# A state-space and mixture-of-experts block: the front taken two batches at a time, with the D product on TensorE and the normalisation shared with GpSimd

## The chip, the cores and the metric

The kernel runs on one core of a Trainium2 chip. The core has five engines that run side by side and wait for each other through semaphores: TensorE (PE; its weight loads are listed as PEld), VectorE (DVE), ScalarE (ACT), GpSimd (POOL) and SyncE (SP, which here only issues DMAs). The metric is the device time of one execution in microseconds. Every view below is of one profiled execution.

## The reference

Sixteen batches of 512 tokens with 256 features are normalised and go through a linear state-space layer and a routed expert layer; both results are added to the input.

```python
xn = layernorm(x)                                   # (16, 512, 256), eps 1e-5
Bu = einsum('bld,nd->bln', xn, B_w)                 # 64 states
h[t] = sigmoid(log_lambda) * h[t-1] + Bu[t]         # the causal convolution, as a recurrence
y = einsum('bln,dn->bld', h, C_w) + D * xn
num = einsum('bsd,ed->bse', xn, waff)               # 8 experts
aff = num / (norm(xn) * norm(waff) + 1e-9)
cap = clip(floor(512 * sigmoid(mean(aff) - thr)), 4, 512)
mask = (expert is argmax of the token) & (rank of the token for that expert in its batch < cap)
moe = sum over e of gelu((xn * mask_e) @ W1_e + b1_e) @ W2_e + b2_e
out = x + y + moe
```

## The kernel before, in words

**Two stages.** The *front* normalises every batch, computes states, the sum x + y and the router's numerators, and splits the expert weights into two 16-bit parts. The *expert stage* gathers tokens in 39 tiles of 256 rows, multiplies them with their expert's weights (lines 836 to 862) and scatters the results. Between the two lies a *passage*: affinities, a search for the capacity threshold, and the places of the tokens.

**Layout.** A batch lies as 128 partitions with 4 token rows of 256 features each (Q = 4, D = 256, K = 2 halves of 128 features). `every_q(x, q)` takes every fourth column of a tile, the 128 tokens that are row q of their partition. All front products are in 32-bit floats, and each of them shows in the trace as two weight loads and two matmuls.

**One batch of the front, in the order of the engines.** DVE takes moments (`moments`, `variance`, L926 to L935); ACT takes the root and DVE the refined reciprocal (`rstd_of`, L943 to L947); ACT writes the normalised rows (`normal`, L525); PE transposes them (`turn`, L675, eight products); ACT copies them out (`turned`, L533) into one of two tiles `xnt`; PE multiplies with B and the router's weights together, 72 columns (`states_in`, L693); DVE runs the recurrence along the 512 tokens (`states`, L953), in which the eight router columns pass with a factor of zero; PE transposes those eight back (`routed`, L699) and multiplies the states with C (`states_out`, L707, four products whose stationary operand is `every_q` of the states); DVE adds the result to x + D xn (`add_y`, L959). x + D xn is made by POOL in two passes of four instructions per batch (L394, L398).

**Weights beside it.** For each of the first twelve of sixteen weight units ACT sums the magnitudes (`weight_sum`, L538), PE spreads the sums (`bound`, L721), DVE makes a power-of-two scale (`scale_from`), ACT writes the high part (`high_part`, L544) and DVE the low part (`low_part`, L982). A unit's `weight_sum` stands on ACT in one batch's turn, and its `bound` on PE one batch later.

**What sets the order.** Every engine's program is written out by hand; there is no scheduler. An engine takes its instructions in their order, so a wait holds all that stands behind it. The loop over the 16 batches on PE is: `turn(b + 1)`, `states_in(b)`, `routed(b - 1)`, `states_out(b - 1)`, `bound`. In the passage PE runs `zero_row` (L750, what an expert gives for a masked token) between the steps that others wait for; L761 are the transposes of the affinities, with which the passage's chain begins, and L780 and L781 the counts per expert.

## Time and profile before

| | |
|---|---|
| time, median of 3 runs (lowest to highest) | 648.92 us (647.56 to 649.32) |
| the profiled execution's own time | 647.61 us |
| its span, first to last instruction | 645.9 us |
| PE, DVE, POOL, ACT busy over the span | 91%, 77%, 71%, 53% |
| granted TensorE clock, mean | 0.951 of 2.4 GHz |
| HBM read and written | 50.64 MB, 27.00 MB |

The span minus the own time is 1.7 us and lies outside the instructions. Times inside the trace count from the first instruction. A busy share is an average over three stages with different limits, so the views below are taken by stage. A granted clock of 1.00 is the level of 2.4 GHz, 0.50 that of 1.2 GHz; other values are means over a stretch.

### The profile page before, as it was taken

Reading aid. Unit: us, or ns where it says so; the run is one execution under the profiler, and the core shown is the slowest. Engines: PE = TensorE matmul, PEld = TensorE weight load, DVE = VectorE, ACT = ScalarE, POOL = GpSimd, SP = SyncE. Lnnn points to the kernel's source line nnn. Section 1 sums busy time; section 2 is a strip of 40 time slices with the busy share of each in tenths; the row PEclk is TensorE's granted clock in tenths of the full one; section 3 lists DMA queues with packets and bytes.
Section 4 is the critical chain, followed back from the end, with each engine's and each line's share of the span. In section 5 each row is a group of like instructions: output and inputs, shape, how many; then the busy total and the mean of one; then the engine's idle time right before and its main releaser. Section 6 shows DMA issues by size and latency. Waiting matters only on the chain.

```text
span 645.9 us, 15995 instructions
## 1 busy us (share of the span) xinstructions
PE 586.8 (91%) x4597; PEld 496.1 (77%) x4598; DVE 500.3 (77%) x971; ACT 339.8 (53%) x637; POOL 460.1 (71%) x629
## 2 busy tenths in 40 slices
PE   2988878898679989978999999999999999999994
PEld 1655555666567879867898989898998989898983
DVE  5789989798999699669778676767676777767673
ACT  4877859755867926534535353535353444444440
POOL 1999987940068626888788888887778777878463
PEclk9988869897897999989999999999999999999998
DMA  8994776628310214342212222222112112211100
GB/s 312 411 371 150 247 254 186 225 110 261 130 43 17 60 30 155 130 132 59 83 58 81 64 66 81 64 71 73 55 47 70 57 44 73 73 45 29 49 30 2
DMA packets 33587, 72.63 MB, mean 112 GB/s; under 512 B 6519, under 2 KB 19088, under 8 KB 33552
## 3 DMA queue, kind: packets, MB, share of 16 engines
q1 hardware_dynamic: 21488, 46.67, 20.5%
q0 software_dynamic: 11232, 25.20, 12.8%
q10 hardware_dynamic: 832, 0.31, 0.2%
q8 instruction: 19, 0.31, 0.2%
q14 instruction: 16, 0.13, 0.1%
HBM read 50.64 MB, written 27.00 MB: 120 GB/s over the span
## 4 chain that ended last, share of the span: by engine, by line
PE 61%; DVE 19%; issue 8%; ACT 6%; POOL 4%; DMA 1%; DVEq 0%; ACTq 0%; POOLq 0%; SPq 0%
PE ps_bu L860 9%; PE ps_bu L861 9%; PE ps_bu L862 9%; PE ps_t L836 4%; PE ps_t L838 4%; PE ps_t L837 4%; PE ps_y L837 4%; PE ps_y L838 4%; PE ps_y L836 4%; ACT area L525 2%; PE ps_y L707 2%; PE ps_bu L693 2%; PE ps_t L675 2%; POOL out L452 2%; DVE wsum L991 1%
## 5 line engine op out<-in xcount | busy, mean ns | idle before, releaser
L860 PE MATMUL ps_bu<-area,ring 128*128 x624 | 170.1, 273 | 1.9 <-issue 1.8
L861 PE MATMUL ps_bu<-area,ring 128*128 x624 | 170.1, 273 | 0.0
L862 PE MATMUL ps_bu<-area,ring 128*128 x624 | 170.1, 273 | 0.0
L1295 DVE SCALAR_TENSOR_TENSOR ring<-ring,h_scale 128x512 f16<-128x512 f32 x156 | 117.8, 755 | 5.5
L638 ACT ACTIVATE ring<-ps_t,b1t,inv_in 128x256 f32<-128x256 f32 x156 | 79.4, 561 | 56.4 <-PE ps_t L838 46.0
L452 POOL DMA_INDIRECT out<-ring,idx_b x78 | 93.0, 1193 | 18.3 <-issue 13.4
L437 POOL DMA_INDIRECT work<-xn_rows,idx_x x78 | 86.7, 1112 | 26.2 <-issue 21.1
L462 POOL DMA_INDIRECT work<-base_rows,idx_b x78 | 90.9, 1165 | 18.0 <-issue 15.2
L1304 DVE SCALAR_TENSOR_TENSOR ring<-ps_bu,inv_out,work 128x256 f32<-128x256 f32 x78 | 34.1, 479 | 77.5 <-PE ps_bu L862 75.8
L638 ACT ACTIVATE ring<-ps_y,b1t,inv_in 128x256 f32<-128x256 f32 x156 | 79.4, 562 | 21.7 <-PE ps_y L838 21.1
L836 PE MATMUL ps_t<-work,area 128*128 128x256 f16 x312 | 87.0, 279 | 2.4 <-issue 2.2
L838 PE MATMUL ps_t<-work,area 128*128 128x256 f16 x312 | 87.0, 279 | 0.0
L837 PE MATMUL ps_t<-work,area 128*128 128x256 f16 x312 | 87.0, 279 | 0.0
L385 POOL TENSOR_TENSOR small<-ones 128x1 f32<-128x1 f32 x156 | 46.4, 297 | 55.6 <-DVE ring L1319 23.7
L836 PE MATMUL ps_y<-work,area 128*128 128x256 f16 x312 | 85.2, 273 | 0.0
L837 PE MATMUL ps_y<-work,area 128*128 128x256 f16 x312 | 85.2, 273 | 0.0
L838 PE MATMUL ps_y<-work,area 128*128 128x256 f16 x312 | 85.2, 273 | 0.0
L1292 DVE TENSOR_SCALAR ring<-ring,h_scale 128x512 f16<-128x512 f32 x156 | 79.3, 509 | 2.1 <-issue 0.3
L394 POOL TENSOR_TENSOR work<-area,d_bc 128x256 f32<-128x256 f32 x64 | 59.2, 957 | 20.9 <-DMA thr_bc<-L_ffn_affinity_threshold 12.0
L860 PEld LDWEIGHTS ps_bu<-area,ring 128*128 128x128 f16 x624 | 61.0, 98 | 9.4 <-issue 2.4
L861 PEld LDWEIGHTS ps_bu<-area,ring 128*128 128x128 f16 x624 | 61.0, 98 | 7.2
L862 PEld LDWEIGHTS ps_bu<-area,ring 128*128 128x128 f16 x624 | 61.0, 98 | 7.0
(272 smaller groups left out, 1075.4 us busy)
## 6 DMA issues: line engine op xcount, KB each, us to landing
ring<-L_ffn_W SPq DMA_DIRECT2D x14, 1024.0 KB, 6.5
xn_rows<-area SPq DMA_DIRECT2D x8, 1024.0 KB, 8.7
base_rows<-area SPq DMA_DIRECT2D x8, 1024.0 KB, 6.9
area<-L_attn_u SPq DMA_DIRECT2D x7, 1024.0 KB, 18.5
work<-L_ffn_W SPq DMA_DIRECT2D x4, 1024.0 KB, 6.1
area<-L_ffn_W SPq DMA_DIRECT2D x2, 1024.0 KB, 6.3
work<-xn_rows,idx_x POOLq DMA_INDIRECT x78, 2.8
work<-base_rows,idx_b POOLq DMA_INDIRECT x78
```

The costliest lines, as they stand in the source:

```text
L437: g.indirect_dma_start(out=xg[r % 2][:, h * D:(h + 1) * D], out_offset=None, in_=xn_dram, in_offset=bass.IndirectOffsetOnAxis(ap=idx_x[:, ...
L452: g.indirect_dma_start(out=out_rows, out_offset=bass.IndirectOffsetOnAxis(ap=idx_b[:, 2 * ro + h:2 * ro + h + 1], axis=0), in_=og[ro % 2][ ...
L462: g.indirect_dma_start(out=bg[rb % 2][:, h * D:(h + 1) * D], out_offset=None, in_=base_dram, in_offset=bass.IndirectOffsetOnAxis(ap=idx_b[ ...
L638: ins = a.activation(h32[:, c * W:(c + 1) * W], ps_h[qt][:, c % CQ * W:(c % CQ + 1) * W], ACT.Gelu, bias=b1t[:, bass.ds(e * C + c, 1)], sc ...
L836: t.matmul(dst, wh, xhi[p][:, k, :], start=(k == 0), stop=False)
L837: t.matmul(dst, wh, xlo[p][:, k, :], start=False, stop=False)
L838: last = t.matmul(dst, wl, xhi[p][:, k, :], start=False, stop=(k == K - 1))
L860: t.matmul(dst, hh, wh, start=(c == 0), stop=False)
L861: t.matmul(dst, hh, wl, start=False, stop=False)
L862: last = t.matmul(dst, hl, wh, start=False, stop=(c == C - 1))
L1292: v.tensor_scalar(hhi[p][:, cs], h32[:, cs], h_scale[:, bass.ds(e, 1)], None, ALU.mult).then_inc(s["f_hhi"], 1)
L1295: v.scalar_tensor_tensor(out=hlo[p][:, cs], in0=h32[:, cs], scalar=h_scale[:, bass.ds(e, 1)], in1=hhi[p][:, cs], op0=ALU.mult, op1=ALU.sub ...
```

## The change

Two batches form a pair, and the front's loop runs over 8 pairs.

- **Statistics.** DVE keeps only the moments. Mean, variance, the power of -0.5 and two refinement steps for a pair are `deviations` on POOL, 19 instructions of 128x8. ACT writes rows 0 and 1 of each batch, POOL rows 2 and 3 (four instructions per pair); PE's `turn` waits for both.
- **States.** `states_in` puts the two batches' 64 states on partitions 0 to 63 and 64 to 127, with four products of 64 columns; one recurrence of 128 partitions serves both. C is laid on both halves of the partitions.
- **Router.** The numerators no longer pass through the recurrence: `routed` multiplies the transposed rows with the router's 8 columns directly, 16 products per pair, each with a stationary operand `every_q(xnt)` of 128x128.
- **D.** POOL's two passes are gone. `states_out` adds, onto the C product in PSUM, the transposed rows times a diagonal of D: 16 products per pair, again with `every_q(xnt)` as the stationary operand and 128 moving columns. `states_out` is cut into halves r = 0 and 1, on either side of `states_in`, and `add_y` follows in the same halves.
- **Weights.** Scales are made for two units at once; both `weight_sum` of a turn stand on ACT behind the copies of the turn's last transposes, and PE's `bound` of the same two at the end of the same turn.
- **Buffers.** `xnt` has four tiles; the homes of the rows and of x + y in `area` are dealt out anew (`XN_AT`, `BASE_AT`), and SP's stores and weight loads follow the pairs. In the passage the C and D products of the last pair and `zero_row(0)` to `zero_row(2)` stand behind the affinities' transposes.

Line numbers of the changed file differ: there `turn` is L699, `states_in` L720, `routed` L730, the C product L742, the D product L747, `bound` L761.

```diff
+            def deviations(i):
+
+                c = slice(2 * i * Q, (2 * i + 2) * Q)
+                st = stats[:, 12 * i * Q:12 * (i + 1) * Q].rearrange("p (t m) -> p t m", m=6)
+                r_, v_, n_, d_, m_ = rstd[:, c], ve[:, c], newt[:, c], sq_d[:, c], sum_d[:, c]
+                pool.wait_ge(s["st_ok"], i + 1)
+                g.tensor_tensor(mean2[:, c], st[:, :, 1], st[:, :, 4], ALU.add)
+                g.tensor_tensor(m_, st[:, :, 2], st[:, :, 5], ALU.add)
+                link(g.tensor_tensor(d_, st[:, :, 1], st[:, :, 4], ALU.subtract))
+                g.tensor_scalar(m_, m_, 1.0 / D, None, ALU.mult)
+                link(g.tensor_tensor(d_, d_, d_, ALU.mult))
+                link(g.tensor_scalar(d_, d_, 0.25, None, ALU.mult))
+                link(g.tensor_tensor(var[:, c], m_, d_, ALU.add))
+                link(g.tensor_scalar(v_, var[:, c], EPS, None, ALU.add))
+                link(g.tensor_tensor(r_, v_, minus_half.to_broadcast([P, 2 * Q]), ALU.pow))
+                for _ in range(2):
+                    link(g.tensor_tensor(n_, r_, r_, ALU.mult))
+                    link(g.tensor_tensor(n_, n_, v_, ALU.mult))
+                    link(g.tensor_scalar(n_, n_, -0.5, 1.5, ALU.mult, ALU.add))
+                    link(g.tensor_tensor(r_, n_, r_, ALU.mult))
+                link(g.tensor_tensor(n_, mean2[:, c], r_, ALU.mult))
+                g.tensor_scalar(nmr[:, c], n_, -0.5, None, ALU.mult).then_inc(s["rstd_ok"], 1)
+                pool.wait_ge(s["rstd_ok"], i + 1)
...
+            for i in range(PAIRS):
+                deviations(i)
+                for b in (2 * i, 2 * i + 1):
+
+                    for q in (2, 3):
+                        t, cols = b * Q + q, slice(q * D, (q + 1) * D)
+                        last = g.tensor_scalar(xn_(b)[:, cols], xu_(b)[:, cols], rstd[:, t:t + 1], nmr[:, t:t + 1],
+                                               ALU.mult, ALU.add)
+                    last.then_inc(s["xq_ok"], 1)
...
             def turned(b):
+
+                wait(act, s["y_ok"], b // 2 * 2 - 2)
+                wait(act, s["num_ok"], b // 2 - 1)
                 for k in range(K):
                     act.wait_ge(s["xt_ok"], K * b + k + 1)
-                    wait(act, s["bu_ok"], b - 1)
-                    a.copy(xnt[b % 2][:, k, :], ps_t[:, k * S:(k + 1) * S]).then_inc(s["xt_out"], 1)
+                    a.copy(xnt[b % 4][:, k, :], ps_t[:, k * S:(k + 1) * S]).then_inc(s["xt_out"], 1)
...
+            for i in range(PAIRS - 1):
+
+                if i + 2 < PAIRS:
+                    normal(2 * i + 4)
+                    normal(2 * i + 5)
+                if i >= 2:
+                    for n in (2 * i - 4, 2 * i - 3):
+                        high_part(n, raw_at(n))
+                if i == 6:
+                    act.wait_ge(s["xnorm_ok"], 1)
+                    a.activation(sq0, xnorm, ACT.Sqrt).then_inc(s["xroot_ok"], 1)
+                turned(2 * i + 2)
+                turned(2 * i + 3)
+                if i == 0:
                     act.wait_ge(s["b1_ok"], 1)
                     a.activation(small[:, 0:E], ps_g[:, 0:E], ACT.Sqrt).then_inc(s["act_const"], 1)
                     a.activation(gelu_b[:, :], b1t[:, :], ACT.Gelu).then_inc(s["gelu_ok"], 1)
-                if b == 13:
-                    act.wait_ge(s["xnorm_ok"], 1)
-                    a.activation(sq0, xnorm, ACT.Sqrt).then_inc(s["xroot_ok"], 1)
-                if b in HIGHS:
-                    high_part(HIGHS.index(b), raw_at(HIGHS.index(b)))
-                if b in SUMS:
-                    weight_sum(SUMS.index(b))
+                else:
+                    weight_sum(2 * i - 2)
+                    weight_sum(2 * i - 1)
...
-            def states_in(b):
-                pe.wait_ge(s["xt_out"], K * (b + 1))
-                wait(pe, s["scan_ok"], b - 1)
+            turn(1)
+
+            def states_in(i):
+
+                pe.wait_ge(s["xt_out"], K * (2 * i + 2))
+                wait(pe, s["scan_ok"], i - 1)
                 for k in range(K):
-                    last = t.matmul(ps_bu[b % 2][0:NE, :], bwk[:, k, :], xnt[b % 2][:, k, :], start=(k == 0), stop=(k == K - 1))
+                    for h in range(2):
+                        last = t.matmul(ps_bu[i % 2][h * N:(h + 1) * N, :], bwk[:, k, 0:N], xnt[(2 * i + h) % 4][:, k, :],
+                                        start=(k == 0), stop=(k == K - 1))
                 last.then_inc(s["bu_ok"], 1)
 
-            def routed(b):
-                pe.wait_ge(s["scan_ok"], b + 1)
-                for q in range(Q):
-                    last = t.transpose(ps_num[:, q * P + b * E:q * P + (b + 1) * E], every_q(hs[b % 2][N:NE, :], q),
-                                       ident[N:NE, N:NE])
+            def routed(i):
+
+                pe.wait_ge(s["xt_out"], K * (2 * i + 2))
+                for b in (2 * i, 2 * i + 1):
+                    for q in range(Q):
+                        for k in range(K):
+                            last = t.matmul(ps_num[:, q * P + b * E:q * P + (b + 1) * E], every_q(xnt[b % 4][:, k, :], q),
+                                            bwk[:, k, N:NE], start=(k == 0), stop=(k == K - 1))
                 last.then_inc(s["num_ok"], 1)
 
-            def states_out(b):
-                pe.wait_ge(s["scan_ok"], b + 1)
-                wait(pe, s["base_ok"], b)
-                for q in range(Q):
-                    last = t.matmul(ps_y[:, q * D:(q + 1) * D], every_q(hs[b % 2][0:N, :], q), ct[0:N, :],
-                                    start=True, stop=True)
+            def states_out(i, r):
+
+                pe.wait_ge(s["scan_ok"], i + 1)
+                pe.wait_ge(s["diag_ok"], 1)
+                wait(pe, s["base_ok"], 2 * i + r)
+                for n in range(2):
+                    q = 2 * r + n
+                    for h in range(2):
+                        t.matmul(ps_y[:, h * 2 * D + n * D:h * 2 * D + (n + 1) * D], every_q(hs[i % 2][h * N:(h + 1) * N, :], q),
+                                 ct[h * N:(h + 1) * N, :], start=True, stop=False)
+                    for h in range(2):
+                        for k in range(K):
+                            at = h * 2 * D + n * D + k * P
+                            last = t.matmul(ps_y[:, at:at + P], every_q(xnt[(2 * i + h) % 4][:, k, :], q), diag_k[:, k, :],
+                                            start=False, stop=(k == K - 1))
                 last.then_inc(s["y_ok"], 1)
...
-            for b in range(B):
-                if b + 1 < B:
-                    turn(b + 1)
-                states_in(b)
-                if b == 0:
+            for i in range(PAIRS - 1):
+                if i > 0:
+                    states_out(i - 1, 0)
+                states_in(i)
+                if i == 0:
                     constants()
-                if b > 0:
-                    routed(b - 1)
-                    if b < B - 1:
-                        states_out(b - 1)
-                if b - 1 in SUMS:
-                    n = SUMS.index(b - 1)
-                    pe.wait_ge(s["wsum_ok"], n + 1)
+                else:
+                    states_out(i - 1, 1)
+                turn(2 * i + 2)
+                routed(i)
+                turn(2 * i + 3)
+                if i > 0:
+
+                    pe.wait_ge(s["wsum_ok"], 2 * i)
                     pe.wait_ge(s["dve_const"], 2)
-                    wait(pe, s["wscale_ok"], n)
-                    bound(n, ps_g[:, 0:P]).then_inc(s["bound_ok"], 1)
+                    wait(pe, s["wscale_ok"], i - 1)
+                    for n in range(2):
+                        last = bound(2 * i - 2 + n, ps_g[:, n * P:(n + 1) * P])
+                    last.then_inc(s["bound_ok"], 1)
+            routed(PAIRS - 1)
+            states_out(PAIRS - 2, 0)
+            states_in(PAIRS - 1)
+            states_out(PAIRS - 2, 1)
...
-            zero_row(0)
-            zero_row(1)
-            routed(B - 1)
             pe.wait_ge(s["aff_ok"], 1)
             pe.wait_ge(s["xt_out"], K * B)
             for q in range(Q):
@@ -762,7 +807,9 @@
             last.then_inc(s["rows_t"], 1)
             pe.wait_ge(s["affsum_ok"], 1)
             t.matmul(ps_num[:, AFF_AT:AFF_AT + 1], ones[:], small[:, 16:17], start=True, stop=True).then_inc(s["aff_t"], 1)
-            states_out(B - 2)
+            zero_row(0)
+            states_out(PAIRS - 1, 0)
+            zero_row(1)
             zero_row(2)
...
+            def states(i):
+                dve.wait_ge(s["bu_ok"], i + 1)
+                wait(dve, s["y_ok"], 2 * i - 2)
+                v.tensor_tensor_scan(hs[i % 2], lam_c.to_broadcast([P, S]), ps_bu[i % 2][:, :], 0.0,
                                      ALU.mult, ALU.add).then_inc(s["scan_ok"], 1)
 
-            def add_y(b):
-                dve.wait_ge(s["y_ok"], b + 1)
-                dve.wait_ge(s["dx_ok"], 2 * b + 2)
-                v.tensor_tensor(xu_(b), ps_y[:, :], xu_(b), ALU.add).then_inc(s["base_ok"], 1)
+            def add_y(i, r):
+
+                dve.wait_ge(s["y_ok"], 2 * i + r + 1)
+                for h in range(2):
+                    x = xu_(2 * i + h)[:, r * 2 * D:(r + 1) * 2 * D]
+                    last = v.tensor_tensor(x, ps_y[:, h * 2 * D:(h + 1) * 2 * D], x, ALU.add)
+                last.then_inc(s["base_ok"], 1)
```

On PE, a batch in the middle of the front before (`ps_t` transposes, `ps_bu` states, `ps_num` router, `ps_y` outputs, `ps_g` bounds; the shapes are output sizes):

```order
L675 MATMUL ps_t<-ident,area 128x128 x8
L693 MATMUL ps_bu<-work,bwt 72x512 x2
L699 MATMUL ps_num<-ident,work 128x8 x4
L707 MATMUL ps_y<-ct,work 128x256 x4
L721 MATMUL ps_g<-ident,wsum 128x128
```

And a pair in the middle of the front now, from its `states_in` to its `bound`; the four rows L742 and L747 stand once more ahead of L720, for the half r = 0:

```order
L720 MATMUL ps_bu<-work,bwt 64x512 x4
L742 MATMUL ps_y<-ct,work 128x256 x2
L747 MATMUL ps_y<-diag,work 128x128 x4
L742 MATMUL ps_y<-ct,work 128x256 x2
L747 MATMUL ps_y<-diag,work 128x128 x4
L699 MATMUL ps_t<-ident,area 128x128 x8
L730 MATMUL ps_num<-bwt,work 128x8 x16
L699 MATMUL ps_t<-ident,area 128x128 x8
L761 MATMUL ps_g<-ident,wsum 128x128 x2
```

Per pair PE had 16 transposes, 4 products for the states, 8 small transposes, 8 C products and 2 bounds; it now has 16, 4, 16 router products, 8 C products, 16 D products and 2 bounds.

On ACT, one pair's turn now (L541 normalises the pair after next, L562 high parts, L551 copies of the transposes, L556 magnitude sums):

```order
L541 ACTIVATE area<-area,work,rstd 128x256 x4
L562 ACTIVATE area<-ring,scale_w 128x2048 x2
L551 COPY work<-ps_t 128x512 x4
L556 ACTIVATE work,wsum<-ring 128x2048 x2
L541 ACTIVATE area<-area,work,rstd 128x256 x4
```

Both sums moved behind the copies of the transposes that PE makes last before `bound`.

On PE in the passage, before, from the affinities' transposes to the counts (L780, L781):

```order
L761 MATMUL ps_t<-ident,work 128x128 x4
L764 MATMUL ps_num<-small,ones 128x1
L707 MATMUL ps_y<-ct,work 128x256 x4
L750 MATMUL ps_g<-ring,gelu_b 128x256 x8
L780 MATMUL ps_bu<-rc,tri 128x8
L781 MATMUL ps_bu<-rc,ones 128x8
```

And now, where L806 are those transposes and L827 and L828 the counts:

```order
L806 MATMUL ps_t<-ident,work 128x128 x4
L809 MATMUL ps_num<-small,ones 128x1
L798 MATMUL ps_t<-ring,gelu_b 128x256 x8
L742 MATMUL ps_y<-ct,work 128x256 x2
L747 MATMUL ps_y<-diag,work 128x128 x4
L742 MATMUL ps_y<-ct,work 128x256 x2
L747 MATMUL ps_y<-diag,work 128x128 x4
L798 MATMUL ps_t<-ring,gelu_b 128x256 x8
L798 MATMUL ps_g<-ring,gelu_b 128x256 x8
L827 MATMUL ps_bu<-rc,tri 128x8
L828 MATMUL ps_bu<-rc,ones 128x8
```

Three zero rows and half of the last pair's outputs now stand ahead of the counts, where one zero row and one batch's outputs stood.

## Rows read from the trace of the kernel before

**Rows 1.** Stages: length; PE, PEld, DVE, ACT, POOL busy; clock, DMA share, GB/s.

```profile
20.00:146.00 126.00, 108.90 (x409) 73.87 (x407) 113.25 (x254) 93.32 (x133) 106.80 (x123) 0.85 0.66 238
146.00:208.00 62.00, 49.49 (x292) 40.50 (x293) 58.82 (x98) 43.07 (x114) 25.03 (x35) 0.86 0.36 115
```

**Rows 2.** Line L953: count, duration ns min/median/max, first and last start.

```profile
L953 DVE TENSOR_TENSOR_SCAN work<-lam,ps_bu x16: 1191/1204/1217, 21.2 to 145.0; 72x512 f32<-72x512 f32 x16
```

**Rows 3.** Timeline of PE, one batch's turn at full clock: start, us, what.

```profile
116.14 0.64 PE L699 MATMUL ps_num<-ident,work 8*128 8x8 f32 x4
116.72 2.23 PE L707 MATMUL ps_y<-ct,work 64*128 64x256 f32 x8
118.88 0.49 PE L721 MATMUL ps_g<-ident,wsum 128*128 128x128 f32 x2
119.21 1.04 PE L675 MATMUL ps_t<-ident,area 128*128 128x128 f32 x8
120.08 1.88 PE L693 MATMUL ps_bu<-work,bwt 128*72 128x512 f32 x4
121.89 0.28 PE L699 MATMUL ps_num<-ident,work 8*128 8x8 f32 x1
```

**Rows 4.** Lines L707 (116.6 to 118.9), L716, L750, L796, L761: loads and products.

```profile
L707 PEld LDWEIGHTS ps_y<-ct,work x8: 305/326/326, 116.7 to 118.3; 64*128 64x128 f32 x8
...
L716 PEld LDWEIGHTS ps_g<-ring,ones x4: 186/190/192, 21.3 to 21.6; 128*128 128x128 f32 x4
...
L750 PE MATMUL ps_t<-ring,gelu_b x32: 379/379/382, 138.3 to 145.0; 128*128 128x256 f32 x32
...
L796 PEld LDWEIGHTS ps_num<-ident,work x4: 196/209/212, 230.6 to 231.0; 128*128 128x128 f32 x4
...
L761 PEld LDWEIGHTS ps_t<-ident,work x4: 138/140/141, 147.7 to 148.0; 128*128 128x128 f32 x4
```

**Rows 5.** Stretches around one fall of the clock, and L707 at low clock (148.7 to 152.2).

```profile
60.50:63.90 3.40, 1.38 (x7) 1.32 (x8) 3.33 (x5) 0.00 (x0) 3.32 (x4) 1.00 0.43 127
...
67.30:70.70 3.40, 3.29 (x10) 2.24 (x11) 3.40 (x3) 3.40 (x3) 3.26 (x2) 0.50 0.73 295
70.70:74.10 3.40, 3.40 (x14) 2.45 (x13) 3.33 (x15) 3.37 (x8) 3.32 (x6) 0.99 0.92 240
...
L707 PEld LDWEIGHTS ps_y<-ct,work x8: 306/333/333, 148.7 to 151.3; 64*128 64x128 f32 x8
L707 PE MATMUL ps_y<-ct,work x8: 587/631/631, 148.7 to 151.7; 64*128 64x256 f32 x8
```

**Rows 6.** Groups on ACT by line, 20 to 146: count, busy us, mean ns, idle before.

```profile
L538 ACT ACTIVATE work<-ring 128x2048 f16<-128x2048 f32 x12 | 22.7, 1896 | 0.0
L533 ACT COPY work<-ps_t 128x512 f32<-128x512 f32 x28 | 14.9, 575 | 2.2 <-PE ps_t L675 2.2
L538 ACT ACTIVATION_READ_ACCUMULATOR work<-ring 128x1 f32 x12 | 2.3, 188 | 0.0
```

**Rows 7.** Groups on DVE by line, 20 to 146.

```profile
L933 DVE BATCH_NORM_AGGREGATE work<-work 128x2 f32<-128x6 f32 x48 | 3.9, 153 | 0.2
```

**Rows 8.** Groups on POOL by line, 146 to the end.

```profile
L385 POOL TENSOR_TENSOR small<-ones 128x1 f32<-128x1 f32 x156 | 46.4, 297 | 55.6 <-DVE ring L1319 23.7 <-PE ps_num L820 19.0 <-POOL idx_x L433 4.5
...
L405 POOL TENSOR_SCALAR work<-work,small 128x512 f32<-128x512 f32 x1 | 0.9, 867 | 0.0
```

**Rows 9.** Timeline of PE in the passage.

```profile
147.68 0.66 PE L761 MATMUL ps_t<-ident,work 128*128 128x128 f32 x4 [0.78 <-DVE work L1092]
...
148.74 3.59 PE L707 MATMUL ps_y<-ct,work 64*128 64x256 f32 x8
152.26 5.59 PE L750 MATMUL ps_g<-ring,gelu_b 128*128 128x256 f32 x16
157.69 0.17 PE L780 MATMUL ps_bu<-rc,tri 128*128 128x8 f16 x1
```

**Rows 10.** The chain that ended last, its first rows: start, us, what.

```profile
5.90 1.42 DVE work L926 x4
```

More of the change, by code:

```diff
@@ L311, in _ @@
             xn_store(0)
+            xn_store(1)
             sp.wait_ge(s["pe_const"], 2)
@@ L1055, in denominators @@
                 link(v.tensor_scalar(den, den, 1e-9, None, ALU.add))
-                weight_scales(SUMS.index(B - 2))
                 link(v.reciprocal(rden, den))
             order, first = small[:, 40:48], small[:, 81:85]
-            for b in range(B):
-                if b > 1:
-                    add_y(b - 2)
-                if b % 2 == 0 and b // 2 + 1 < PAIRS:
-                    rstd_of(b // 2 + 1)
-                if b + 4 < B:
-                    last = moments(b + 4)
-                    if b % 2 == 1:
-                        link(last)
-                        variance((b + 3) // 2)
-                if b == 13:
+            for i in range(PAIRS - 1):
+                if i > 0:
+                    add_y(i - 1, 0)
+                if i >= 2:
+                    weight_scales(i - 2)
+                states(i)
+                if i > 0:
+                    add_y(i - 1, 1)
+                if i == 0:
+                    setup()
+                if i + 3 < PAIRS:
+                    moments(2 * i + 6)
+                    moments(2 * i + 7)
+                if i == 0:
+                    w_norms()
+                if i == 4:
+                    dve.wait_ge(s["bmax_in"], 16)
+                    v.tensor_reduce(bmax[:, E:2 * E], b1_all.rearrange("a (p e) -> a e p", e=E), AX.X, ALU.max).then_inc(s["bmax_used"], 1)
+                if i == 5:
                     link(v.memset(cnt[:, 0:1], 0.0))
@@ L1098, in _ @@
             link(v.tensor_reduce(best, te(pick), AX.X, ALU.max))
+            add_y(PAIRS - 2, 0)
+            states(PAIRS - 1)
+            add_y(PAIRS - 2, 1)
+            weight_scales(UNIT_PAIRS - 1)
             dve.wait_ge(s["rows_ok"], 1)
@@ L1160, in _ @@
             link(v.tensor_copy(low16, both(lo_i)))
-            add_y(B - 1)
+            add_y(PAIRS - 1, 1)
             dve.wait_ge(s["consts"], 2)
```

243 lines of the change are left out of this document (96 added, 147 removed).

## The prediction

> **What bounds the kernel now.** I read the busy time by stage first. The expert stage, the last 438 us, isn't touched. In the front's loop no engine is full: over 126 us DVE is busy 113, PE 109, POOL 107, ACT 93 [rows 1]. It is a ring of short waits, and its pace is best read from the recurrence, which runs once per batch: 16 starts from 21.2 to 145.0 are 8.25 us per batch, 16.5 us per pair [rows 2]. The passage begins with the affinities' transposes at 147.7 [rows 9]. So the question is what a pair costs on each engine after the change, and whether the dearest engine stays below 16.5 us.
>
> **PE, piece by piece, at full clock.** Start to start within one batch [rows 3]: small router transposes 0.58, C products 2.16, a bound 0.33, eight transposes 0.87, the states' products 1.81. Per batch 5.75, per pair 11.5 us, so PE had 5 us to spare in each pair.
>
> The new products all have one thing in common with the C products: their stationary operand is every fourth column of a tile. What does such a load cost? Eight loads of L707 start within 1.6 us of each other, 0.23 us apart; four loads of L716, whose 128 columns lie side by side, start 0.10 apart [rows 4]. The L707 products have 256 moving columns, and such products alone (L750: 31 steps from 138.3 to 145.0) come 0.216 apart, so L707 could be bound by products and not by loads. But the durations speak for the load: 326 ns against 190 for the same 128 columns, 136 more, and 0.10 + 0.136 = 0.24. The same stands in the transposes, where only the step differs: L796, which reads every fourth column, loads in 209 ns, L761 in 140 [rows 4]. I take 0.23 us for a load of this kind, and 0.11 (L716, rounded up) as the lower bound. No row shows such a load under a short product.
>
> Each 32-bit product shows as two loads and two matmuls. Per pair:
>
> - `routed`: 16 products, 32 loads of 0.23: 7.4 us. The eight moving columns hide none of it. Before: 1.2.
> - D: 16 products, 32 loads: 7.4 us, new (128 moving columns need half of 0.216, less than the load).
> - C: 16 loads of 0.23: 3.7, as before.
> - Transposes 1.7, states' products 3.6, bounds 0.7, as before.
> - Changes between 64-row, 64-column and full tiles: the C group takes 2.16 where 8 x 0.23 is 1.84, so 0.3 for a change [rows 3]. C and D alternate, which makes 8 changes, `states_in` 2 more: 3.0.
>
> Sum 27.5 us. Two things can lower it. The two batches' C products stand on different halves of the rows, and the states' products on different halves of the columns; if the halves ran side by side, half of 3.7 + 3.6 is saved. No row shows two tiles at once; the nearest is L707 alone, and the bounds are 0 and 3.65. I take the middle, 1.8. The Trainium skill says in TensorEngine Tiling (Array Packing), Key Properties, that different tiles can load and multiply in parallel, and that a change of the tiling mode drains the engine: the change's 0.3 us agrees, and by the first half the sum would be 1.8 lower.
>
> **The wait for the sums.** PE's `bound` now waits for magnitude sums that ACT starts only after copying the transposes that PE has just made. From the end of `turn` that is one copy, 0.6, and two sums of 1.90 + 0.19 [rows 6]: 4.8 us in each turn from the second on, with nothing on PE to cover it; behind `bound` queue the next pair's C and D products. Before, a sum had a whole batch of cover.
>
> **The clock.** PE fell to 1.2 GHz after a stretch with 1.38 us of work in 3.4 and came back after it had been busy 3.29 of 3.40 at that level [rows 5]. Each turn now has 7.4 us of eight-column products and then 4.8 us of idle time, so I expect a fall in each. The strided loads lose little by it (333 ns against 326), the C products go from 0.23 to 0.43 (8 from 148.7 to 151.7) [rows 5]; products bound by their columns take twice as long. If the low level lasts from the second `turn` to the end of `states_in`: 0.9 + 0.3 + 8 x 0.2 + 3.6 = 6.4. Bounds 0 and, with all of the pair at the low level, 9.3. I take 4.5, nearer the 6.4, since the waits come in every turn.
>
> A turn is then 27.5 + 4.8 - 1.8 + 4.5 = 35.0 us.
>
> **The other engines stay below.** DVE: 113.25 of 126 us is 14.8 per pair; it loses 8 aggregates of 153 ns [rows 7], one recurrence of 1.2 [rows 2] and the roots. Its `add_y` waits for PE. ACT halves `normal`. POOL: 19 small instructions, 0.30 each by L385, for which I allow 0.4 with the wait between; four of 128x256, at most 0.87 each by L405, which is twice as long [rows 8]; with 1 us for the power that is about 11, for which no row shows a price. SP's stores and loads have 35 us per pair, ample.
>
> **The start.** The second moments end at 7.3 [rows 10]. With the roots on POOL two pairs take until 7.3 + 2 x 11 = 29. Then come transposes, `routed` and transposes of the first turn, 9.2: it ends at 38.
>
> **The sum.** Six turns of 35.0 from 38: 248. After the loop PE has `routed` 7.4, both output halves 13.5 with their changes, `states_in` 4.2: 25, with side-by-side saving and low clock set against each other. The affinities' transposes start at 273 instead of 147.7: +125.3. In the passage the counts came 10.0 us after them [rows 9]; now 1.1 to L707's old place, three zero rows of 16 x 0.216 and half of a pair's outputs, 6.75, stand ahead: 18.2, so +8.2. The rest is unchanged. The profiled execution's own 647.6 (its span of 645.9 and 1.7 around it; 1.3 below the median) gives 647.6 + 125.3 + 8.2 = **781 us**. With full clock and the halves wholly side by side each of 7 turns is 6.35 shorter: 737. With all of the front and the zero rows at the low level, 4.8 x 7 + 10 longer: 825.
>
> **Rivals.**
>
> *The load is cheap.* A load of every fourth column costs what L716's does, and L707 was bound by its 256 columns. Then 64 loads per pair save 0.12 each, 7.7, in seven turns 54, and 2 in the passage: 725. For it: 0.23 lies so near 0.216. Against: the 136 ns in two kinds of load. Chance 0.17. The Trainium skill, in TensorE: Matmul & The Clock Gate, LDWEIGHTS (loading the stationary operand), gives a load's time by its columns alone, about 107 ns for 128; L716 agrees, L707's and L796's durations don't, and by that rule this rival would be the result.
>
> *PE isn't the bound (the other side).* If D and `routed` fitted into PE's idle time, the relieved DVE would set the pace: 14.8 - 1.2 - 1.2 = 12.4 per pair, 4.1 less, 29 in seven turns, and 8.2 lost in the passage: 627. This decides only where PE's turn is under 16.5: without D and `routed`, with all savings, it is 27.5 - 14.8 - 3.65 + 4.8 = 13.9, so the 64 loads would have 2.6 us, 0.04 each. Even L716 takes 0.10. Chance 0.04.
>
> *POOL's roots.* The power or the small instructions are slow. At 0.87 for each of 23 instructions POOL needs 20 us per pair and the power could take 15 before POOL is the bound; with a power of 25 a pair costs 45, eight make 360, and `routed` and the tail follow: about 880. For it: L405's 0.87, if a small one took as long; against: L385 at 0.30 [rows 8]. Chance 0.06.
>
> *The forecast*, PE bound by strided loads and the new wait: 0.73, its own range 737 to 825.
>
> **Range and chances.** 720 to 825 takes in the forecast's bounds and most of the cheap-load case. Faster or slower by 0.3%, about 2 us, is what a measurement of this kernel can tell from no change. Only the second rival is faster: 0.04; within 0.3%: 0.01; slower: 0.95.
>
> **What would show it.** In the new profile: `routed`'s 32 loads start 0.23 apart and a group takes 7.4 us; L747 the same; before `bound` PE is idle about 4.8 us, released by ACT's sum; recurrences come 35 us apart; the affinities' transposes start near 273; the counts 18 us later; the expert stage is as before. Wrong it would be if the loads came 0.11 apart, if tiles overlapped so that C and the states' products took half, if PE waited for POOL's rows, or if the clock stayed at 2.4 GHz through `states_in`.

## The result, and the profile after

The changed kernel takes 744.21 us (median of 4 runs, 741.88 to 744.97) against 649.12 for the kernel before, run beside it: a ratio of 1.146, 95% interval 1.143 to 1.150. That is slower, as forecast, and 37 us less slow than the forecast of 781. The profiled execution took 744.97 us; its span is 743.2.

One turn of PE, from the states' products of one pair to those of the next (timeline; compare [rows 3], which is a batch and not a pair):

```profile
103.70 1.94 PE L720 MATMUL ps_bu<-work,bwt 128*64 128x512 f32 x8
105.57 0.84 PE L742 MATMUL ps_y<-ct,work 64*128 64x256 f32 x4
106.34 2.13 PE L747 MATMUL ps_y<-diag,work 128*128 128x128 f32 x8
108.41 0.84 PE L742 MATMUL ps_y<-ct,work 64*128 64x256 f32 x4
109.18 2.13 PE L747 MATMUL ps_y<-diag,work 128*128 128x128 f32 x8
111.15 1.04 PE L699 MATMUL ps_t<-ident,area 128*128 128x128 f32 x8
112.02 7.53 PE L730 MATMUL ps_num<-bwt,work 128*128 128x8 f32 x32
119.40 1.95 PE L699 MATMUL ps_t<-ident,area 128*128 128x128 f32 x8
126.02 1.22 PE L761 MATMUL ps_g<-ident,wsum 128*128 128x128 f32 x4 [4.67 <-ACT work L556]
127.18 1.25 PE L742 MATMUL ps_y<-ct,work 64*128 64x256 f32 x4
128.35 2.23 PE L747 MATMUL ps_y<-diag,work 128*128 128x128 f32 x8
130.52 1.25 PE L742 MATMUL ps_y<-ct,work 64*128 64x256 f32 x4
131.69 2.13 PE L747 MATMUL ps_y<-diag,work 128*128 128x128 f32 x8
133.76 1.94 PE L720 MATMUL ps_bu<-work,bwt 128*64 128x512 f32 x8
```

Read it by starts: 30.06 us for a pair (133.76 - 103.70), where the kernel before took 16.5 [rows 2]. `routed` fills 7.38 of it, four groups of D 2.06 to 2.17 each, and between 121.35 and 126.02 PE stands still and is released by ACT's sum (L556).

Three views more: the recurrence, the loads of one `routed` and one group of states' products, by line (durations ns, first and last start); the waits of PE and the longest of DVE from 20 to 240 us (total, times, longest); and the stretches of that turn by granted clock (length; busy time of PE, PEld, DVE, ACT, POOL; clock, DMA share, GB/s):

```profile
L980 DVE TENSOR_TENSOR_SCAN work<-lam,ps_bu x8: 1220/1220/1222, 25.0 to 232.3; 128x512 f32<-128x512 f32 x8
L730 PEld LDWEIGHTS ps_num<-bwt,work x32: 308/330/330, 111.9 to 119.1; 128*128 128x128 f32 x32
L720 PE MATMUL ps_bu<-work,bwt x8: 592/592/644, 103.7 to 105.0; 128*64 128x512 f32 x8
```

```profile
PE ps_g L761 <- ACT work L556: 28.0, 6, 4.7
PE ps_bu L720 <- ACT work L551: 0.8, 1, 0.8
DVE area L988 <- PE ps_y L747: 108.1, 14, 18.2
```

```profile
102.00:115.50 13.50, 13.50 (x64) 11.42 (x63) 7.57 (x19) 4.97 (x4) 0.16 (x1) 1.00 0.15 59
115.50:132.60 17.10, 12.43 (x50) 10.32 (x49) 4.27 (x2) 7.15 (x10) 11.48 (x23) 0.50 0.53 200
132.60:146.20 13.60, 13.60 (x65) 11.52 (x64) 8.22 (x19) 4.97 (x4) 0.71 (x4) 1.00 0.20 78
```

The loads of `routed` start (119.1 - 111.9) / 31 = 0.23 us apart, as forecast from [rows 4]. PE is busy whenever it doesn't wait for ACT, and DVE is idle more than half of the time. PE runs at 1.2 GHz (clock 0.50) from the middle of `routed` until just before the next states' products.

The passage and the first product of the expert stage (timeline of PE, to set against [rows 9]; the last row is the same place in the kernel before):

```profile
237.76 0.60 PE L806 MATMUL ps_t<-ident,work 128*128 128x128 f32 x4
...
247.55 3.62 PE L798 MATMUL ps_t<-ring,gelu_b 128*128 128x256 f32 x16
251.00 3.62 PE L798 MATMUL ps_g<-ring,gelu_b 128*128 128x256 f32 x16
254.46 0.17 PE L827 MATMUL ps_bu<-rc,tri 128*128 128x8 f16 x1
...
293.43 0.39 PE L883 MATMUL ps_t<-work,area 128*128 128x256 f16 x1 [2.90 <-issue]
```

```profile
194.73 0.39 PE L836 MATMUL ps_t<-work,area 128*128 128x256 f16 x1 [1.97 <-issue]
```

The affinities' transposes (L806) come 90 us later than in [rows 9], the counts (L827) 16.7 us behind them. The expert stage begins at 293.4 instead of 194.7, 98.7 later, and then takes as long as before (449.8 against 451.2).

### The profile page after: what moved, and what is told of

Its sections match the earlier page's. It is cut to its first block, busy times and chain, and to the rows that moved or that the text cites. A ratio compares the mean times of both kernels' runs of the same rounds, so it can differ in the third digit from the quotient of the medians.

```text
span 743.2 us, 16704 instructions
## 1 busy us (share of the span) xinstructions
PE 673.5 (91%) x5045; PEld 589.5 (79%) x5046; DVE 464.4 (62%) x840; ACT 324.3 (44%) x596; POOL 421.2 (57%) x686
## 4 chain that ended last, share of the span: by engine, by line
PE 77%; DVE 6%; ACT 5%; issue 5%; POOL 5%; DMA 2%; DVEq 0%; ACTq 0%; POOLq 0%; SPq 0%
PE ps_y L747 8%; PE ps_num L730 8%; PE ps_bu L909 7%; PE ps_bu L907 7%; PE ps_bu L908 7%; PE ps_t L883 4%; PE ps_t L884 4%; PE ps_t L885 4%; PE ps_y L885 4%; PE ps_y L883 4%; PE ps_y L884 4%; PE ps_y L742 4%; PE ps_t L699 3%; ACT work L556 3%; PE ps_bu L720 2%
## 5 line engine op out<-in xcount | busy, mean ns | idle before, releaser
L472 POOL DMA_INDIRECT out<-ring,idx_b x78 | 95.0, 1218 | 18.3 <-issue 13.4
L482 POOL DMA_INDIRECT work<-base_rows,idx_b x78 | 89.4, 1146 | 18.0 <-issue 15.2
L457 POOL DMA_INDIRECT work<-xn_rows,idx_x x78 | 82.8, 1061 | 26.8 <-issue 21.6
L883 PE MATMUL ps_t<-work,area 128*128 128x256 f16 x312 | 86.0, 276 | 3.5 <-issue 3.5
L988 DVE TENSOR_TENSOR area<-ps_y,area 128x512 f32<-128x512 f32 x32 | 20.6, 686 | 108.6 <-PE ps_y L747 108.6
L884 PE MATMUL ps_t<-work,area 128*128 128x256 f16 x312 | 85.9, 275 | 0.0
L885 PE MATMUL ps_t<-work,area 128*128 128x256 f16 x312 | 85.8, 275 | 0.0
L382 POOL TENSOR_TENSOR small<-ones 128x1 f32<-128x1 f32 x156 | 49.7, 319 | 61.7 <-DVE ring L1354 23.7
L747 PEld LDWEIGHTS ps_y<-diag,work 128*128 128x128 f32 x256 | 62.2, 327 | 11.4 <-issue 11.4
L747 PE MATMUL ps_y<-diag,work 128*128 128x128 f32 x256 | 68.8, 419 | 0.0
L907 PEld LDWEIGHTS ps_bu<-area,ring 128*128 128x128 f16 x624 | 61.1, 98 | 8.6 <-issue 1.6
```

Of the source, the lines that this page charges most:

```text
L457: g.indirect_dma_start(out=xg[r % 2][:, h * D:(h + 1) * D], out_offset=None, in_=xn_dram, in_offset=bass.IndirectOffsetOnAxis(ap=idx_x[:, ...
L472: g.indirect_dma_start(out=out_rows, out_offset=bass.IndirectOffsetOnAxis(ap=idx_b[:, 2 * ro + h:2 * ro + h + 1], axis=0), in_=og[ro % 2][ ...
L482: g.indirect_dma_start(out=bg[rb % 2][:, h * D:(h + 1) * D], out_offset=None, in_=base_dram, in_offset=bass.IndirectOffsetOnAxis(ap=idx_b[ ...
L747: last = t.matmul(ps_y[:, at:at + P], every_q(xnt[(2 * i + h) % 4][:, k, :], q), diag_k[:, k, :], start=False, stop=(k == K - 1))
L883: t.matmul(dst, wh, xhi[p][:, k, :], start=(k == 0), stop=False)
L884: t.matmul(dst, wh, xlo[p][:, k, :], start=False, stop=False)
```

## The experiments

The theory after the result: PE sets the pace; 64 strided loads per pair and the wait for ACT's sums are the cost, and the fall of the clock adds to both. The rivals: the loads are bound by something else; the wait only moves; POOL's roots set the pace; the products of two halves of the array don't run side by side. "Pace" below is the mean distance of the recurrences from the second to the seventh, in us; times are medians.

| run | us | ratio to before (95%) | pace |
|---|---|---|---|
| changed kernel | 744.2 | 1.146 (1.143 to 1.150) | 29.9 |
| e1 rows side by side | 707.0 | 1.090 (1.086 to 1.094) | 24.5 |
| e2 late bounds | 712.0 | 1.098 (1.094 to 1.102) | 24.1 |
| e3 early counts | 739.3 | 1.139 (1.135 to 1.142) | 29.9 |
| e4 longer roots | 758.1 | 1.169 (1.164 to 1.173) | 30.0 |
| e5 = e1 + e2 + e3 | 669.2 | 1.032 (1.030 to 1.035) | 18.7 |
| e6 without D | 685.3 | 1.057 (1.054 to 1.060) | 22.2 |
| e7 one half after the other | 743.1 | 1.146 (1.143 to 1.149) | 29.9 |
| e8 wait filled | 737.5 | 1.137 (1.134 to 1.140) | 28.7 |
| e9 = e5, other stride | 657.3 | 1.012 (1.010 to 1.014) | 16.9 |
| e10 = e9, early passage | 653.2 | 1.006 (1.005 to 1.007) | 17.0 |
| e11 = e10, router spread | 653.9 | 1.006 (1.004 to 1.009) | 16.7 |
| e12 = e11, tail spread | 653.4 | 1.006 (1.004 to 1.008) | 16.9 |

**e1: the strided loads.**

```diff
-last = t.transpose(every_q(ps_t[:, k * S:(k + 1) * S], q),
+last = t.transpose(ps_t[:, k * S + q * P:k * S + (q + 1) * P],
...
-every_q(xnt[b % 4][:, k, :], q)                    # routed, and D alike
+xnt[b % 4][:, k, q * P:(q + 1) * P]
...
-bwk[:, k, 0:N], xnt[(2 * i + h) % 4][:, k, :],
+bwk[:, k, 0:N], xnt[(2 * i + h) % 4][:, k, :].rearrange("n (q p) -> n p q", q=Q),
```

> The transposes write each of the four token rows side by side, so the stationary operands of the router's and of D's products (64 loads in a turn) are 128 neighbouring columns instead of every fourth; the states' products read their moving operand in the old order, the C products keep every fourth column. Theory (strided loads are the dear part): a load falls from 0.233 us to about 0.11, a turn from 29.6 to about 21.7 us; 256 router loads and 224 of D stand ahead of the affinities' transposes and 32 of D behind, 512 x 0.123 = 63 us, so about 682 us. Rival (the wait before the bounds and the low clock are what costs, and the loads are bound by something else): the 64 loads keep their 0.23, 735 to 745 us. Between them: the loads get cheaper but run at 1.2 GHz for half of the turn, where they take about 0.21, which halves the gain: about 713 us.

37 us less, and the loads did what the theory said (the states' products, a group of D and `routed`, all at full clock, timeline of e1):

```profile
114.78 3.79 PE L720 MATMUL ps_bu<-work,bwt 128*64 128x512 f32 x8
...
121.13 1.16 PE L748 MATMUL ps_y<-diag,work 128*128 128x128 f32 x8
...
123.00 3.64 PE L731 MATMUL ps_num<-bwt,work 128*128 128x8 f32 x32
```

`routed` fell from 7.53 to 3.64 us, 0.11 per load, and a group of D from 2.13 to 1.16. That the load was the price, and not the product, is shown: the moving operands are the same. But 63 us were expected. The states' products, which now read their moving operand with a step, went from 1.94 to 3.79. The expectation had no term for that; eight times 1.85 is 15 us of the 26 that are missing, and e9 tests it. For the rest the low clock is the likely cause, as the case between the two expected: a group of D behind the wait, at 110.74, still takes 2.07 us. No run takes this part by itself.

**e2: the wait.** `bound` with its waits moves behind the next turn's first half.

```diff
                 if i > 0:
                     states_out(i - 1, 0)
+                if i > 1:
+                    bounds(i - 1)
                 states_in(i)
...
                 turn(2 * i + 3)
-                if i > 0:
...
```

> The bounds of a turn's two weight units stand behind the first output half of the next turn, so that PE no longer waits for ACT's sums. Theory (the wait is dead time, and brings the fall of the clock): 6 x 4.7 = 28 us less, and if the clock then stays at 2.4 GHz another 6 x 2.4 = 14 us less: 703 to 717 us. Rival (the wait only moves: PE waits as long for rows, copies or sums a little later): less than 10 us, 735 to 745.

32 us less, in the expected range: PE has no idle time left in the loop. Two stretches of e2, one turn together (columns as above):

```profile
64.45:81.52 17.07, 17.07 (x82) 14.64 (x81) 9.21 (x19) 8.75 (x10) 1.84 (x2) 1.00 0.22 87
81.52:88.35 6.83, 6.83 (x29) 5.87 (x29) 2.65 (x2) 3.07 (x4) 6.14 (x12) 0.50 1.00 365
```

The low clock shrinks from 17.1 to 6.8 us of a turn, but it doesn't go, although PE is busy all the time: the clock falls 5.1 us into `routed`, so the fall doesn't need the wait.

**e3: the counts.** `zero_row(1)` and `zero_row(2)` move from ahead of the counts to behind them.

> In the passage two zero rows, which stood ahead of the counts, move behind them. Theory (the counts wait for PE, not for DVE): DVE has the ranks ready 9.5 us after the affinities' transposes, the counts came 16.7 after them, so about 7 us less: 736 to 739 us. Rival (the passage's chain is DVE's or ACT's search, and the counts have slack): no change, 743 to 746 us.

4.9 us less, somewhat under the 6.9 that the counts gained: they come at 247.6, 9.8 us behind the transposes (10.0 before the change [rows 9]), and the expert stage starts 5.8 us earlier. The counts did wait for PE.

**e4: POOL.**

```diff
-                for _ in range(2):
+                for _ in range(6):
```

> Six refinement steps of the root instead of two: 16 more small instructions on POOL for each pair, about 0.3 us each, 4.8 us per pair. Theory (POOL's roots matter only ahead of the first turn): two pairs' delay at the start, 5 to 10 us, and none later since a pair then takes POOL 14 us of a turn's 29.6: 749 to 755 us. Rival (POOL sets the pace of the pairs): 8 x 4.8 = 38 us, about 783 us.

13.9 us more. The first recurrence comes 4.5 us later, the second 12.0, and every later one 11.9 to 12.4: the delay arises at the start, and none in the loop. The mechanism is the theory's; its size was too small, since three pairs' roots (3 x 16 x 0.28 = 13.4) stand ahead of the first turn's end and not two: PE's second transposes in that turn wait 5.6 us more for ACT's copies (L551), and on ACT `normal` of the third pair, which waits for its roots, stands ahead of them. That wait in e4:

```profile
47.92 1.94 PE L699 MATMUL ps_t<-ident,area 128*128 128x128 f32 x8 [5.56 <-ACT work L551]
```

POOL in the changed kernel, groups by line up to 130 us (count, busy, mean ns, idle before):

```profile
L417 POOL TENSOR_SCALAR area<-area,rstd,work 128x256 f32<-128x256 f32 x28 | 15.3, 559 | 0.7
L401 POOL TENSOR_TENSOR rstd<-work,small 128x8 f32<-128x8 f32 x7 | 11.7, 1667 | 0.6
L394 POOL TENSOR_TENSOR work<-work 128x8 f32<-128x8 f32 x7 | 5.6, 805 | 0.0
...
L405 POOL TENSOR_SCALAR work<-work 128x8 f32<-128x8 f32 x14 | 2.8, 202 | 1.2
```

The power takes 1.67 us and a small instruction 0.2; the mean of 0.8 for L394 comes from two pairs in which it took 2.30 (see the last section).

**e5: the three edits together.**

> The three edits together: rows side by side in the transposed tile, the bounds behind the next turn's first output half, the counts ahead of two zero rows. Theory (loads, wait and clock are all there is): a turn of 24.1 us, as it is with the late bounds, loses 64 x 0.122 = 7.8 us and comes to 16.3; six turns from the second recurrence at about 43 us, a tail of 20 and the counts 9.7 us after the affinities' transposes give 645 to 655 us, level with the kernel before; with the low clock still in a quarter of each turn about 665. Rival (another engine or a wait sets the pace below 20 us a turn): 675 us or more.

669 us and not 645 to 655, a pace of 18.7 and not 16.3. PE waits only 1.2 us between 60 and 140 us, so nothing else sets the pace: PE's own pieces are longer than the sum had them. Two rows of e5 show which:

```profile
98.76 3.78 PE L720 MATMUL ps_bu<-work,bwt 128*64 128x512 f32 x8
...
149.93 7.00 PE L731 MATMUL ps_num<-bwt,work 128*128 128x8 f32 x32 [0.68 <-ACT work L551]
```

The states' products are as long as in e1, at full clock too. And behind the loop `routed` at 1.2 GHz takes twice its 3.64: a load of neighbouring columns pays for the low clock, where the strided one hardly did (333 against 326 ns in [rows 4, 5]).

**e6: D's price.** The D products are left out of `states_out`.

> The D products are left out, so the output lacks D times xn; nothing else is changed. Theory (a D product costs its two strided loads): 32 x 0.233 = 7.5 us in each of eight pairs, 60 us, and up to 1.5 us per pair for the tile changes that go with them: 672 to 685 us. Rival (D lies beside other work, or the low clock takes the gain back): less than 40 us, over 705.

58.9 us less, at the upper edge of the theory's range; the output of this kernel lacks D times xn. The pace falls by 7.7 us, the 7.5 of 32 loads and little more: D costs what its loads cost, and nothing hides it. It is the larger part of the 95 us lost.

**e7: the halves of the array.**

```diff
-                for k in range(K):
-                    for h in range(2):
+                for h in range(2):
+                    for k in range(K):
                         last = t.matmul(ps_bu[i % 2][h * N:(h + 1) * N, :], bwk[:, k, 0:N], ...
```

> In the states' products the two batches no longer alternate: first both halves of the features of one batch, then of the other, so that successive products stand in the same half of the columns. Theory (products in two halves run side by side, and that is why a pair's states' products take 1.9 us): they then take 3 to 3.6 us, 1.1 to 1.7 us more in each of eight pairs: 753 to 758 us. Rival (they are short because a product of 64 columns is cheap): no change, 742 to 746 us.

No change, and yet not the rival's reason. One group of e7:

```profile
L720 PE MATMUL ps_bu<-work,bwt x8: 592/592/643, 101.6 to 102.9; 128*64 128x512 f32 x8
```

Eight matmuls start within 1.3 us. In the kernel before four matmuls of 512 moving columns took 1.88 from the first start to the last end, 0.43 apart [rows 3]. In this group of e7 the starts come in pairs, 13 to 14 ns within a pair, and the pairs are 0.43 to 0.48 apart: each matmul keeps its length, and two run at once. So it is not that a product of 64 columns is cheap, and the program's order within the group doesn't matter. The theory's condition (that they must alternate) fell; side by side they are. The Trainium skill says in TensorEngine Tiling (Array Packing), Key Properties, that different tiles can multiply in parallel; the pairs agree.

**e8: the wait filled.**

```diff
+                    for _ in range(5):
+                        t.matmul(ps_g[:, 2 * P:2 * P + D], ident[:], ct[:, :], start=True, stop=True)
                     pe.wait_ge(s["wsum_ok"], 2 * i)
```

> In the wait ahead of the bounds PE multiplies five times the identity with C into an unused part of PSUM, 2.2 us at 2.4 GHz and 4.3 at 1.2, which fits into the wait of 4.7; the results are not used. Theory (the idle time keeps the clock low behind it): bounds and the first C products then run at 2.4 GHz, 1.5 us less in each of six turns: about 735 us. Rival (the clock falls in the eight-column products and comes back with its own delay, whatever stands in the wait): no change, 742 to 747 us.

6.7 us less with more work on PE. In e8:

```profile
117.28 4.19 PE L779 MATMUL ps_g<-ct,ident 128*128 128x256 f32 x10
122.15 0.71 PE L761 MATMUL ps_g<-ident,wsum 128*128 128x128 f32 x4 [0.69 <-ACT work L556]
122.80 0.84 PE L742 MATMUL ps_y<-ct,work 64*128 64x256 f32 x4
```

Bounds and C products run at full level behind it (0.71 and 0.84 instead of 1.22 and 1.25): what the idle time had cost through the clock is 1.2 us of a turn (29.9 - 28.7), a little under the 1.5 expected.

**e9: which access with a step is dear.** As e5, but the step stands where PE writes.

```diff
-ps_bu[i % 2][h * N:(h + 1) * N, :]
+ps_bu[i % 2][h * N:(h + 1) * N, :].rearrange("n (p q) -> n q p", q=Q)
...
-xnt[(2 * i + h) % 4][:, k, :].rearrange("n (q p) -> n p q", q=Q)
+xnt[(2 * i + h) % 4][:, k, :].rearrange("n (q p) -> n q p", q=Q)
```

> As the run with the three edits, but the token order is restored where PE writes the states' products (every fourth column of PSUM), and their moving operand is read side by side again. Theory (reading the moving operand with a step made those products 1.86 us dearer per pair, 3.79 instead of 1.93): they come back to 1.9 to 2.0 us, eight times 1.86 is 15 us less: about 654 us; a turn then has 16.4 us. Rival (the products are long because of the tile halves or the clock, or ACT's sums set the pace at 18.2 us): 664 to 670 us.

11.9 us less than e5. In e9 the products are back at their length:

```profile
110.17 1.94 PE L720 MATMUL ps_bu<-work,bwt 128*64 128x512 f32 x8
```

The pace is 16.9 instead of the 16.4 worked out; part of the turns still have 1.2 GHz for 3.4 to 6.8 us.

**e10, e11, e12: towards a version that beats the kernel before.** e10 transposes the affinities ahead of the last states' products and makes ranks and counts earlier; e11 cuts `routed` into two groups of eight products (16 matmuls each), the second behind the next turn's first half; e12 does that behind the loop too.

> As the run before it in this list, with a new order behind the loop: PE transposes the affinities ahead of the last pair's states' products and makes the counts right behind the last pair-but-one's outputs, and DVE makes the ranks ahead of the last recurrence. Theory (the passage's chain goes through the ranks, which need the affinities alone, and PE's queue held them up): transposes 8 us and counts up to 10 us earlier, of which DVE's own queue gives back a part: 5 to 8 us less, 646 to 650 us, level with the kernel before. Rival (the search on ACT or DVE's own work sets the end of the passage): less than 2 us, 652 to 656.

> As the run with the early passage, but the router's products of a pair's second batch stand between the next turn's first output half and its bounds instead of behind the first batch's, so that 16 short products stand in a row and not 32; behind the loop all that are left come together. Theory (the run of eight-column products brings the fall of the clock, and what stands behind it pays): the low stretches of 3.4 to 6.8 us in the loop go, about 1.5 us each in some four turns: 646 to 649 us. Rival (the short products lower the clock wherever they stand, or ACT's sums then end last): 652 to 655 us.

> As the run before it in this list, and behind the loop too the last pair-but-one's first output half stands between the last pair's two groups of router products. Theory (as above): the low stretch of 13.7 us behind the loop, in which 32 router products took 7.0 instead of 3.5 us, goes or halves, 3 to 5 us more than the run before it gains: 642 to 646 us, below the kernel before. Rival (the affinities, which now wait for those outputs, hold up the passage by as much): no gain over the run before it.

e10 gained 4.1 us, short of the 5 to 8. Its counts come 9.6 us earlier than in e9 (158.8 against 168.4), but the expert stage only 2.6 (203.0 against 205.6): behind the counts another chain now ends last, as its rival had it in part. In e11 that chain goes through DVE's sums of the last pair's outputs (L996), which wait for PE; no run takes it apart. e11 and e12 gained nothing over e10, though e11 has the theory's mechanism: two of its turns take 15.0 us each, at full level (stretches by clock, as above; the last one shows that DMA traffic alone doesn't bring the clock down):

```profile
39.80:84.20 44.40, 41.54 (x300) 33.60 (x300) 27.31 (x52) 25.84 (x34) 23.35 (x54) 1.00 0.56 212
84.20:91.00 6.80, 5.99 (x24) 4.44 (x24) 3.05 (x2) 5.66 (x8) 6.22 (x10) 0.50 0.97 354
67.00:72.00 5.00, 5.00 (x39) 4.26 (x36) 5.00 (x5) 4.89 (x6) 4.22 (x2) 1.00 1.01 366
```

Then PE waits, and the chain behind that wait is another one (timelines of DVE, POOL, ACT and PE of e11):

```profile
67.61 4.60 DVE L1020 SCALAR_TENSOR_TENSOR area<-ring,scale_w,area 128x2048 f16<-128x2048 f32 x2
67.78 2.23 POOL L393 TENSOR_TENSOR work<-work 128x8 f32<-128x8 f32 x1 [6.16 <-DVE work L981]
69.98 2.30 POOL L394 TENSOR_TENSOR work<-work 128x8 f32<-128x8 f32 x1
72.24 0.21 POOL L395 TENSOR_TENSOR work<-work 128x8 f32<-128x8 f32 x1
78.54 2.08 ACT L541 ACTIVATE area<-area,work,rstd 128x256 f32<-128x256 f32 x4 [6.55 <-POOL work L408]
80.52 3.88 ACT L562 ACTIVATE area<-ring,scale_w 128x2048 f16<-128x2048 f32 x2
84.30 1.04 ACT L551 COPY work<-ps_t 128x512 f32<-128x512 f32 x2
85.01 1.94 PE L699 MATMUL ps_t<-ident,area 128*128 128x128 f32 x8 [3.67 <-ACT work L551]
```

POOL waits for DVE's moments, ACT for POOL's roots, and PE for ACT's copies, which stand on ACT behind `normal` and two `high_part`. Two of POOL's instructions take 2.2 and 2.3 us there instead of 0.2, 4.1 us more together and thus more than PE's wait of 3.67; by these rows (an estimate, not run) most of the wait would be gone without it. This turn takes 21.4 us and the two behind it 16.4 and 15.8: a ring of short waits, as before the change, not PE alone. In e12 the low stretches behind the loop last 10.2 and 3.4 us, together as long as e10's 13.6, so they didn't go. No version of this front beat the kernel before; the best are 0.6% slower.

## Why the prediction was right, and where its size was off

**Right.** PE is the bound, from loads of every fourth column: 0.233 us apart under products of eight columns, 7.38 for `routed`, the same spacing for D. e1 shows the load as the cause and e6 the price of D. The wait for the sums was forecast at 4.8 and is 4.67 in each of six turns (28.0 us in all). POOL's roots count only ahead of the first turn (e4).

**Luck.** The first turn ended at 38 as forecast, but by two errors: its transposes started at 27.0 and not at 29, since the roots cost 8.9 us per pair and not 11, and the turn's three steps took 10.9 and not 9.2, since both groups of transposes took twice their length (1.74 and 1.88 from start to start against 0.87). The passage lost 8.6 us to the first product of the expert stage, against 8.2: the counts took 6.7 of it and not 8.2, and 1.9 came behind them, where the prediction saw no change. And of the two pairs of loads from which 0.23 was read, the second (L796 and L761) differs by 69 ns and not by 136.

**The step that was off is the turn's sum: 35.0 forecast, 30.06 read.** Three of its terms were too dear.

- *Side by side, -1.8.* I took the middle between 0 and 3.65 for want of a row. The halves run wholly side by side (e7): eight matmuls of the states in 1.87 (start to start) where the sum had 3.6 for them, a C group of four in 0.77. The term was 3.65, 1.85 us per turn more.
- *Low clock, +4.5.* The clock fell in each turn, as forecast, but in the middle of `routed` and not behind it, and it was back at 2.4 GHz at 132.6, before the states' products. What paid for it: the second transposes 0.87, the bounds 0.5, two C products with their D 1.0 (a half took 6.58 from 127.18, and 5.58 at full level from 105.57). Together 2.4, so 2.1 less.
- *Tile changes, 10 x 0.3.* A D group takes 2.06 where 8 x 0.233 is 1.86, a C group 0.77 where two loads in a row take 0.47: 0.5 for a pair of changes, and under 0.1 around the states' products. About 2.1 instead of 3.0.

Together 4.9 per turn, 35.0 - 4.9 = 30.1. The six turns, from 37.9 to 216.4, took 178.5 us instead of 210, and the tail behind the loop 21.4 instead of 25 by the same terms: the affinities' transposes stood at 237.8 and not at 273. With the counts' 16.7 instead of 18.2, the 1.9 lost behind them and an expert stage shorter by 1.4, this is the 36 us between 781 and the profiled 745.0.

**The rivals.** The cheap load would have given 725, nearer to the time than the forecast itself, but by luck: its condition failed, the loads are dear, and it was the overlap that was undervalued. That PE isn't the bound fell with DVE's waits (108 us for PE's outputs, L988, between 20 and 240). POOL's power was 1.67 us, far from the 15 at which POOL would have been the bound.

By the Trainium skill's rule that a load's time depends on its columns alone (TensorE: Matmul & The Clock Gate, LDWEIGHTS (loading the stationary operand)), e1 should have changed nothing; its 0.11 us agrees with that rule, the 0.233 does not. The measurement decides.

**Where the 95 us went.** The edits add up: alone, e1, e2 and e3 give back 37.2, 32.2 and 4.9 us, 74.3 together, and e5 with all three gives back 75.0. e9 makes it 87, by three causes: operands read with a step, a wait with no cover, and two zero rows ahead of the counts. What is left is 8 us in e9, and 4 in e10. In e9's loop a pair costs as much as two batches did before (16.9 against 16.5 [rows 2]), and nothing is won. Most of what is left lies behind the loop: e9's seventh recurrence comes 2.7 us later than the fourteenth of the kernel before, its last one (155.3) 10.3 us later than the last there [rows 2].

## What to carry to other kernels

Work moved onto an idle engine must be costed by the access pattern of each operand: here the arithmetic of `routed` and D was small, and the step of their stationary operand doubled their price; put the step where the result is written. When two rows bound a term and none lies between (overlap: none or all), look for the mechanism rather than take the middle. And read what a new order puts directly ahead of a wait: one batch of distance covered the sums before, and moving the bounds by half a turn covered them again.

## Not expected of the hardware

- A moving operand of 512 columns read with a step (four columns 128 apart, then the next four) makes eight products take 3.79 us instead of 1.94, at the same clock (e1, e9); writing the result to every fourth column of PSUM costs nothing that shows (1.94). The Trainium skill's page SBUF — State Buffer, in the section on the DMA port swizzle, says that consecutive accesses to one line of 16 bytes in SBUF run at full bandwidth, and that each access that crosses to a new line pays a penalty. The steps here are 16 bytes (loads of every fourth 32-bit column) and 512 bytes (this moving operand), so each column lies in a new line, which agrees with both doublings. The Trainium skill's page also says that any non-contiguous access to PSUM slows matmuls down significantly; e9 doesn't show that.
- Loads of every fourth column take 0.23 us at both levels of the clock; loads of neighbouring columns 0.11 at 2.4 GHz (e1) and 0.21 at 1.2 (e5).
- A POOL instruction of 128x8 that takes 0.2 us took 2.23 and 2.30 beside DVE's L1020 (e11), as long as one of the two L1020 each (4.60 for both). The Trainium skill's GPSIMD Engine Reference, Specifications, names contention with DVE instructions that have two SBUF inputs, as L1020 has; the rows agree. In the changed kernel, where that DVE line is L1012, the same POOL lines (L393, L394) took 0.21 us in six pairs, once beside the recurrence, and 2.23 and 2.30 in the two pairs in which they stood beside L1012.
- In e2, 32 eight-column matmuls in a row, 7.4 us, brought 0.50 in every turn though PE was never idle. With neighbouring columns the same 32 take 3.5 us, and the clock fell in some turns of e9 and not in others: behind the group at 116.5 it stayed at 1.00 to 135. With 16 in a row it stayed at 1.00 for 44 us of e11.
